# Mamba block with SwiGLU: residual sums on TensorE, one float32r selection pass, another order of jobs

**Profile.** The page is one execution under the profiler, slowest core; times in us unless marked ns, Lnnn a source line. Parts: engine busy times, 40 slices in busy tenths (PEclk is TensorE's granted clock), DMA queues, the critical chain, the costliest instruction groups (busy, mean ns, idle before and its releaser), DMA issues.

```text
span 608.5 us, 5732 instructions
## 1 busy us (share of the span) xinstructions
PE 425.8 (70%) x1477; PEld 172.9 (28%) x1477; DVE 534.5 (88%) x582; ACT 355.9 (58%) x594; POOL 398.3 (65%) x176
## 2 busy tenths in 40 slices
PE   4898586786598595887598695887597694467353
PEld 3332121322232241323232241322242241113142
DVE  4779997989998998989998999989998999999822
ACT  2675874496547675496547775497537774443221
POOL 5588597567776777576776688566776688575000
PEclk9988886997988987987988787987988787777756
DMA  8084044300660044400560043400660044400000
GB/s 213 2 180 98 0 89 95 93 1 1 137 152 5 1 99 80 114 0 0 138 151 4 0 97 93 103 0 0 138 155 0 0 99 92 103 1 0 17 1 18
DMA packets 27360, 39.11 MB, mean 64 GB/s; under 512 B 3816, under 2 KB 10056, under 8 KB 27344
## 3 DMA queue, kind: packets, MB, share of 16 engines
q1 hardware_dynamic: 25424, 38.51, 28.0%
q10 hardware_dynamic: 1920, 0.42, 0.4%
HBM read 3.27 MB, written 2.10 MB: 9 GB/s over the span
## 4 chain that ended last, share of the span: by engine, by line
DVE 37%; issue 22%; POOL 16%; PE 10%; ACT 7%; SPq 4%; DMA 3%; DVEq 1%; POOLq 0%; ACTq 0%
DVE state L904 19%; POOL prod L742 11%; DVE weighted L913 9%; SPq L326 4%; DMA du_rep<-z_wm 2%; PE dense_ps L449 2%; DVE g L920 1%; POOL rs L762 1%; ACT decay_ps L554 1%; DVE g_act L955 1%; PE dense_ps L447 1%; PE y_ps L427 1%; ACT L578 1%; ACT x L565 1%; DVE g_act L951 1%
## 5 line engine op out<-in xcount | busy, mean ns | idle before, releaser
L904 DVE TENSOR_TENSOR_SCAN state<-decay_ps,prod 128x512 f32<-128x512 f32 x256 | 299.2, 1208 | 32.1 <-ACT decay_ps L554 16.7
L742 POOL TENSOR_TENSOR prod<-du_rep,b_rep 128x2048 f32<-128x2048 f32 x63 | 284.8, 4530 | 41.5 <-DVE state L904 35.7
L554 ACT ACTIVATE decay_ps<-delta_rep,a_neg 128x512 f32<-128x512 f32 x252 | 169.8, 687 | 74.6 <-DVE state L904 74.2
L913 DVE TENSOR_TENSOR weighted<-state,c_ps 128x2048 f32<-128x2048 f32 x64 | 146.4, 2287 | 2.7 <-DVE state L904 0.6
L416 PE MATMUL c_ps<-xd,pick 96*128 96x512 f32 x128 | 84.4, 747 | 86.3 <-DVE weighted L913 86.3
L427 PE MATMUL y_ps<-weighted,gather 128*32 128x512 f32 x512 | 87.2, 760 | 6.4 <-DVE weighted L913 6.4
L762 POOL TENSOR_TENSOR rs<-ve,powm 128x4 f32<-128x4 f32 x16 | 16.2, 1012 | 104.5 <-ACT nm L560 104.5
L447 PE MATMUL dense_ps<-h_t,tap_t 128*128 128x512 f32 x128 | 58.9, 604 | 6.5 <-ACT h_t L599 6.5
L416 PEld LDWEIGHTS c_ps<-xd,pick 96*128 96x128 f32 x128 | 25.0, 222 | 120.0 <-DVE weighted L913 111.9
L559 ACT ACTIVATE ve<-mv 128x4 f32<-128x4 f32 x16 | 3.3, 206 | 71.4 <-DVE mv L939 44.1
L746 POOL TENSOR_TENSOR z_wm<-z_e,z_wm 128x512 f32<-128x512 f32 x15 | 18.7, 1269 | 30.3 <-ACT z_wm L622 25.3
(11 more groups left out here) (125 smaller groups left out, 550.0 us busy)
## 6 DMA issues: line engine op xcount, KB each, us to landing
du_rep<-z_wm SPq DMA_DIRECT2D x64, 256.0 KB, 5.0
delta_rep<-z_ln SPq DMA_DIRECT2D x64, 256.0 KB, 4.8
out_dram<-y_out SPq DMA_DIRECT2D x8, 256.0 KB, 4.6
state<-L_attn_in_proj_w_in ACTq DMA_DIRECT2D x1, 256.0 KB, 4.1
x_all<-L_attn_x_in SPq DMA_DIRECT2D x1, 256.0 KB, 4.5
weighted<-L_ffn_w_gate_in SPq DMA_DIRECT2D x1, 192.0 KB, 10.7
weighted<-L_ffn_w_up_in SPq DMA_DIRECT2D x1, 192.0 KB, 4.3
weighted<-L_ffn_w_down_in SPq DMA_DIRECT2D x1, 192.0 KB, 5.1
```

Of the source, the lines that this page charges most:

```text
L554: A(decay_ps[n % DECAYS][:, :], decay_ps[n % DECAYS][:, :] if spread_first else delta_rep[:, h, c, :], ACT.Exp, scale=a_neg[:, col:col + 1 ...
L742: TT(prod[quad % 2][:, :, :], du_rep[:, h, :, :], b, ALU.mult).then_inc(prod_ready, 1)
L904: dve.tensor_tensor_scan(state[:, n % BLOCKS, :], decay_ps[n % DECAYS][:, :], prod[n // BLOCKS % 2][:, n % BLOCKS, :], 0.0, ALU.mult, ALU. ...
L913: TT(weighted[quad % 2][:, :, :], state[:, :, :], c_ps[:, :].unsqueeze(1).broadcast_to([P, BLOCKS, T]), ALU.mult).then_inc(weighted_ready, 1)
```

**Old kernel.**

| what | value |
|---|---|
| median of 3 runs | 611.58 us (610.78 to 611.78) |
| the profiled execution, time | 610.23 us |
| its span in the trace | 608.5 us |
| PE busy | 425.8 us (70%) |
| DVE busy | 534.5 us (88%) |
| ACT busy | 355.9 us (58%) |
| POOL busy | 398.3 us (65%) |
| chain that ended last | DVE 37%, issue 22%, POOL 16%, PE 10%, ACT 7% |

**Task.**

```python
h = x * jax.lax.rsqrt(jnp.mean(x * x, axis=-1, keepdims=True) + 1e-05) * norm_w
xs, res = jnp.split(h @ in_proj_w.T, 2, axis=-1)          # 256 each
u = _silu(causal depthwise convolution of xs, 4 taps, + conv_b)
delta, Bm, Cm = jnp.split(u @ x_proj_w.T, [64, 80], axis=-1)   # 64, 16, 16
delta = jax.nn.softplus(delta @ dt_proj_w.T + dt_proj_b)
deltaA = jnp.exp(jnp.einsum('bld,dn->bldn', delta, A))
deltaB_u = (delta * u)[..., None] * Bm[:, :, None, :]
state = dA * state + dBu        # scan along the 512 rows, per (256 channels x 16 states)
y = jnp.einsum('bdn,bn->bd', state, c)
attn = ((y + u * D) * _silu(res)) @ out_proj_w.T + x_copy
x = _layernorm(x + attn)
x = _layernorm(x + (_silu(x @ wg.T) * (x @ wu.T)) @ wd.T)  # int32 weights / 127
```

**Patch.** Both residual sums become matmuls that accumulate in PSUM (`twice` is two times the identity), and ScalarE copies the sums out. The normalised rows go through gate and up as one float32 matmul instead of two float32r ones. Rows B and C of the projection are computed twice, in partitions 64 to 95 and 96 to 127; the upper copy is replaced by the remainder of its float32r rounding, and one float32r matmul selects and adds both. `state` has two buffers. The small layernorm operations move from ScalarE to GpSimd, the final normalisation into the next batch but one, and jobs and steps get another order. The loop keeps four of the batches' iterations; two more are written out.

```diff
-        PLAN = [["C", "S", "h", "xs0", "proj"],
-                ["C", "S", "xs1", "res0"],
-                ["C", "res1", "S", "xd"],
-                ["C", "S", "z0", "z1", "x1"],
-                ["C", "S", "gate0", "up0", "gate1", "up1", "gate2"],
-                ["C", "S", "up2", "b0", "b1"],
-                ["C", "S", "down0", "down1", "b2", "b3"],
-                ["C", "S"]]
+        PLAN = [["h", "C", "S", "xs0", "proj"],
+                ["C", "S", "xs1"],
+                ["S", "C"],
+                ["res0", "res1", "xd", "S", "z0", "z1", "C"],
+                ["S", "x1", "C", "gate0", "up0", "up1", "gate1", "gate2"],
+                ["C", "b0", "up2", "b1", "S"],
+                ["C", "down", "b2", "S"],
+                ["b3", "C", "S"]]
...
+        ACT_AT = {"hx": 0, "y": 7, "h": 1, "r1": 7, "silu": 11, "xd": 12, "x1n": 16, "z": (15, 15), "x1": 17,
+                  "ze": 17, "zw": 19, "zwm": 20, "ln": 20, "gate": (19, 20, 23), "b": (24, 28, 29, 29), "down": 28}
+        DVE_AT = {"combine": (17, 2), "stats1": 9, "gate": (19, 21, 22), "up": (21, 22, 23), "stats2": 29}
+        POOL_AT = {1: [], 2: [], 3: ["norm1"], 4: [], 5: ["low", "error0", "error1", "soften0"], 6: ["scale0"],
+                   7: ["soften1"], 8: ["scale1", "norm2"]}
...
-                mm(c_ps[:, :], pick[:, CHUNKS + quad % CHUNKS, :], xd[it.now][:, :], start=True, stop=True
+                mm(c_ps[:, :], pick[R:, CHUNKS + quad % CHUNKS, :], bc[it.now][R:, :], start=True, stop=True
...
-                    last = mm(ps[:, :], pick[:, n, :], xd[it.next][:, :], start=True, stop=True)
+                    if n == (1 if it.k0 == -1 else 0):
+                        it.wait(pe, low_ready, 1, 1, 1)
+                    last = mm(ps[:, :], pick[R:, n, :], bc[it.next][R:, :], start=True, stop=True)
...
-                            last = mm(ps[:, i * P:(i + 1) * P], g[:, h, i * P:(i + 1) * P],
-                                      out_t[:, h, :], start=(h == 0), stop=(h == HALVES - 1))
+                            mm(ps[:, i * P:(i + 1) * P], g[:, h, i * P:(i + 1) * P], out_t[:, h, :],
+                               start=(h == 0), stop=False)
...
+                        last = mm(ps[:, i * P:(i + 1) * P], twice[:, :], xk, start=False, stop=True)
...
-                    mm(ps[:, :], w, x1_hi[:, :], start=True, stop=False)
-                    last = mm(ps[:, :], w, x1_lo[:, :], start=False, stop=True)
+                    last = mm(ps[:, :], (gate_t if kind == "gate" else up_t)[:, n, :], x1_t[:, :], start=True, stop=True)
...
+                        last = mm(ps[:, i * P:(i + 1) * P], ident[:, :], x1[:, i, :], start=False, stop=True)
...
+            def take_xd(it):
...
+                it.wait_full(act, "xd")
+                it.wait(act, low_ready, 1, 0, 1)
+                A(xd[:, :], it.ps("xd")[:, :], ACT.Copy).then_inc(xd_ready, 1)
+                it.take(A(bc[it.next][R:, :], it.ps("xd")[R:, :], ACT.Copy), "xd")
...
+                if it.done and step == at["y"]:
+                    normalise(it, -2, y_out[it.now], y_out[it.now], rs2, nmr2, shift2_ready).then_inc(y_ready, 1)
+                if it.outs and step == at["r1"]:
+                    it.wait_full(act, "proj")
+                    it.take(A(r1[:, :, :], it.ps("proj")[:, :].rearrange("p (i m) -> p i m", m=M), ACT.Copy), "proj")
...
+                if it.outs and step == at["down"]:
+                    act.wait_ge(y_free[it.next], 16 + 16 * ((it.k0 - 1) // 2) + 8 * it.ahead)
+                    it.wait_full(act, "down")
+                    it.take(A(y_out[it.next][:, :, :], it.ps("down")[:, :].rearrange("p (i m) -> p i m", m=M),
+                              ACT.Copy), "down")
...
+            def low(it, quad=0):
...
+                it.wait_taken(pool, "xd")
+                TT(bc[it.next][XC:, :], xd[XC:, :], bc[it.next][XC:, :].bitcast(f32), ALU.subtract).then_inc(low_ready, 1)
...
+                TT(ve[:, :], mv[:, :, 1], epsm[:, :], ALU.add)
+                TT(nm[:, :], mv[:, :, 0], minus[:, :], ALU.mult).then_inc(ve_ready, 1)
...
-                    if it.ins and quad == 5:
-                        error(it, 0)
-                        error(it, 1)
-                    if it.ins and quad == 6:
-                        soften(it, 0)
-                        scale_u(it, 0)
-                    if it.ins and quad == 7:
-                        soften(it, 1)
...
-                it.wait(dve, weighted_ready, QUADS, 0, n // BLOCKS)
+                if n % BLOCKS == 0:
+                    it.wait(dve, weighted_ready, QUADS, 0, n // BLOCKS - 1)
...
-                dve.tensor_tensor_scan(state[:, n % BLOCKS, :], decay_ps[n % DECAYS][:, :],
+                dve.tensor_tensor_scan(state[n // BLOCKS % 2][:, n % BLOCKS, :], decay_ps[n % DECAYS][:, :],
...
-                        it.take(STT(out=r1[:, :, :], in0=xk, scalar=2.0,
-                                    in1=it.ps("proj")[:, :].rearrange("p (i m) -> p i m", m=M),
-                                    op0=ALU.mult, op1=ALU.add), "proj")
...
-                        it.take(TT(x1_lo[:, :], it.ps("x1")[:, :], x1_hi[:, :].bitcast(f32), ALU.subtract), "x1")
...
-                        it.take(STT(out=r2[:, 2 * n:2 * n + 2, :],
-                                    in0=it.ps(f"down{n}")[:, 0:2 * M].rearrange("p (i m) -> p i m", m=M),
-                                    scalar=SILU2, in1=x1[:, 2 * n:2 * n + 2, :],
-                                    op0=ALU.mult, op1=ALU.add), f"down{n}")
```

More of the change, by code:

```diff
@@ L119, in room @@
             return cut
-        cut = room(state[:, :, :])
+        cut = room(state[0][:, :, :])
         in_raw = cut(P, 2 * HALVES * M).rearrange("p (c m) -> p c m", m=M)
@@ L158, in mamba_swiglu_postln @@
         y_ps = pb("y_ps")
-        dense_ps = [pb(f"dense_ps{i}") for i in range(3)]
+        dense_ps = [pb(f"dense_ps{i}") for i in range(DENSE)]
         ld_x0 = sem("ld_x0")
@@ L187, in mamba_swiglu_postln @@
         hx_ready = sem("hx_ready")
-        full = [sem(f"full{i}") for i in range(3)]
-        taken = [sem(f"taken{i}") for i in range(3)]
+        full = [sem(f"full{i}") for i in range(DENSE)]
+        taken = [sem(f"taken{i}") for i in range(DENSE)]
+        xd_ready = sem("xd_ready")
+        low_ready = sem("low_ready")
         z_step = sem("z_step")
@@ L262, in __init__ @@
                 earlier = [n for k in range(-1, k0) for n in jobs_of(k)]
-                self.before = [sum(BANK[n] == b for n in earlier) for b in range(3)]
+                self.before = [sum(BANK[n] == b for n in earlier) for b in range(DENSE)]
             def count(self, each, batch, n):
@@ L334, in iteration @@
                     halves = [value(it.count(HALVES, 1, h + 1)) for h in range(HALVES)]
-                if it.outs:
-                    done, row = value(it.count(1, -1, 1)), value((it.k0 - 1 + it.ahead) * T)
+                if it.done:
+                    done, row = value(it.count(1, -2, 1)), value((it.k0 - 2 + it.ahead) * T)
+                if it.done:
+                    rows = y_rows[row:row + T, :] if isinstance(row, int) else y_rows[bass.ds(row, T), :]
+                    sp.wait_ge(y_ready, done)
+                    sp.dma_start(rows.rearrange("(i t) m -> t i m", t=P), y_out[it.now][:, :, :]
+                                 ).then_inc(y_free[it.now], 16)
                 if it.ins:
@@ L472, in job @@
                     if name == "gate0":
-                        it.wait(pe, x1_hi_ready, 1, -1, 1)
                         it.wait_taken(pe, "x1")
-                    w = (gate_t if kind == "gate" else up_t)[:, n, :]
-                    mm(ps[:, :], w, x1_hi[:, :], start=True, stop=False)
-                    last = mm(ps[:, :], w, x1_lo[:, :], start=False, stop=True)
+                    last = mm(ps[:, :], (gate_t if kind == "gate" else up_t)[:, n, :], x1_t[:, :], start=True, stop=True)
                 elif kind == "down":
                     it.wait_taken(pe, f"up{HID - 1}")
-                    for i in range(2):
+                    for i in range(TILES):
                         for b in range(HID):
-                            last = mm(ps[:, i * P:(i + 1) * P], g_act[:, b, (2 * n + i) * P:(2 * n + i + 1) * P],
-                                      down_t[:, b, :], start=(b == 0), stop=(b == HID - 1))
+                            mm(ps[:, i * P:(i + 1) * P], g_act[:, b, i * P:(i + 1) * P], down_t[:, b, :],
+                               start=(b == 0), stop=False)
+                        last = mm(ps[:, i * P:(i + 1) * P], ident[:, :], x1[:, i, :], start=False, stop=True)
                 last.then_inc(full[BANK[name]], 1)
@@ L555, in exp_decay, with normalise @@
                   ACT.Exp, scale=a_neg[:, col:col + 1]).then_inc(decay_ready, 1)
[L557 to L563, removed]
+            def normalise(it, batch, dst, src, rs, nmr, shift_ready):
+                it.wait(act, shift_ready, 1, batch, 1)
                 for i in range(TILES):
```

(100 more changed lines are left out.)

188 lines of the change are left out of this document (105 added, 83 removed).

**Outcome.** The edit saved 3.1% of the run time.

The changed kernel takes 592.33 us (median of 4 runs, 589.94 to 592.75); the kernel before took 611.18 us beside it. The ratio is 0.969, with a 95% interval of 0.9654 to 0.9725: 18.9 us or 3.1% faster. The profiled execution took 592.75 us, with a span of 591.0 us.

The account below looks back on a forecast made before the run. The prediction took VectorE to bound the steady state, busy for 88% of the span. Its sum, 611.6 - 15 - 5 - 7 + 4 = 588.6, was rounded to 588 us, range 573 to 603.

Parts of the forecast that it names:

- VectorE's removed work, 15 us: On VectorE: residual sums and the normalised rows' remainder, 17.3 us together, leave it; about 15 us count as gain.
- The second state buffer, 5 us: VectorE's scans start behind a weighting without its completion: 3.1 us of waits saved, perhaps 2 us of pipelining besides.
- GpSimd's products, 7 us, by delta's copies leaving before du: Earlier softplus pieces on GpSimd let delta's copies leave before du is ready, saving some 7 of 9.9 us scan waits.
- TensorE stays off the path: TensorE gets less selection work and more residual work, and stays off the path; no time was counted for it.
- 4 us given back on ScalarE: Three more ScalarE copies a batch (14 us in all) and Ln ahead of the second tanh, partly relieved: 4 us net lost.
- Head and drain about unchanged: The kernel's start and its end after the last batch were to take about the same time as before.

**Why the prediction was right, and where its terms were wrong.**

The forecast was 588 us with a range of 573 to 603 (its sum gives 588.6); 592.33 us were measured. Direction and size hold, and so does the main idea: VectorE sets the pace of the steady state, and work taken off it shortens every batch. Its single terms fared worse than their sum.

The main cause: a full batch, from one product `g` of VectorE to the same product of the next batch, fell from 68.4 to 64.8 us. VectorE works 2.2 us less in it, because the two residual sums and the split of the normalised rows have left it. With these put back the kernel took 602.8 us, 10.4 us more, and a full batch 66.4 us. The other 2.0 us a batch (68.4 to 66.4) are shorter waits, and no run takes them apart: in the six full batches the scans waited 24.0 us before and 10.2 us after, for decays from ScalarE 12.9 and 8.9, for products from GpSimd 6.0 and 1.4; waits of the gate products for tanhs took 6.1 us of this back.

Two conditions are shown. TensorE's selections of B and C became cheap (115.8 us busy before, 58.1 us after), which makes room for the sums that left VectorE: with the selections alone back in float32 the kernel took 638.8 us, 46.5 us more and 28 us slower than before the change. And in the new order Ln has to stand ahead of the second tanh: with Ln between the second and the third, and delta's first half later on GpSimd, the kernel took 603.2 us; with the latter alone 594.1 us, so Ln's place carries 9.1 us. That is no gain over the kernel before, where Ln stood behind all three tanhs and no gate product of a full batch waited. These losses overlap and are not to be added up.

- *VectorE's removed work, 15 us.* Right in kind, somewhat large: putting it back cost 10.4 us net. In the traces it is 11.3 us: 9.6 in the six full batches and 3.8 in the first and the last, less 2.1 that the drain won.
- *The second state buffer, 5 us.* Wrong as a term: with one buffer the six full batches took 389.05 instead of 388.95 us and the whole 2.2 us more. The pause after a weighting is absorbed in waits for decays and products that come right behind it.
- *GpSimd's products, 7 us, by delta's copies leaving before du.* The waits fell as forecast, from 9.9 to 3.0 us, but not by that road: with delta late again the full batches lost nothing, and only the second batch waited 4.3 us. What the traces show instead, and no run tested: before the change the small layernorm operations stood ahead of the next batch's first product on GpSimd and waited for ScalarE (2.7 us a batch); now they stand behind it.
- *TensorE stays off the path.* This step failed. TensorE's total is the same (425.8 and 426.2 us), but ScalarE now copies its sums out of PSUM, in one queue with the decays, so a late matmul delays a scan. Float32 selections, about 10 us of TensorE work a batch, lengthened a batch by 6.8 us.
- *4 us given back on ScalarE.* The second tanh does wait behind Ln, 1.0 us a batch; in the six full batches the gate products wait 6.1 us, and nothing before. That the decays come less late in this stretch holds too: one wait a batch behind ScalarE's SiLUs fell from 1.5 to 2.0 us to 0.46 us, but no run shows which of the moves did it.
- *Head and drain about unchanged.* This step failed too: the first batch takes 3.4 us more and the drain 3.1 us, more than the 4 us between 588 and 592. The first scan began 4.6 us later. One GpSimd selection beside VectorE's scalings accounts for 1.9 us, which came back when it was moved. Another 1.3 us arise between VectorE's relu of the second half of delta (`z_pos`) and the first scan, 5.3 us before and 6.6 us after: by the trace a selection of B waits there for the PSUM bank of z1 (the projection of that second half), and delta's spreading over partitions stands behind it in TensorE's queue. No run tests that, and the last 1.4 us stay open. In the drain it is mostly gate and up as float32: the first gate matmul to the first down matmul took 10.0 us after and 6.6 us before, and with VectorE's work put back, gate and up in float32r again, the drain was 2.1 us shorter. The drain's timeline after, with TensorE at its lower clock (granted 0.50) until 574.3 us:

```profile
569.08 2.05 PE L495 MATMUL dense_ps<-x_t,gate_t 128*128 128x512 f32 x2 [0.78 <-ACT x_t L656]
...
570.92 3.59 PE L495 MATMUL dense_ps<-x_t,up_t 128*128 128x512 f32 x4
...
574.34 1.89 PE L495 MATMUL dense_ps<-x_t,gate_t 128*128 128x512 f32 x4
...
579.06 0.91 PE L500 MATMUL dense_ps<-down_t,g_act 128*128 128x128 f32 x6 [1.15 <-DVE g_act L994]
```

That the forecast lay so close is in part luck. VectorE's work brought 11.3 us in the traces where 15 were forecast. All the rest of the change was to bring 5 + 7 - 4 = 8 us; it brought 12.9 us in the seven later batches, by waits that fell elsewhere than forecast, and lost 6.7 us at the two ends, for which the sum had no term.

**What to carry to other kernels.**

When work leaves the limiting engine, ask which queue takes it over and what stands behind it there: a copy on the engine that also feeds the scans ties them to TensorE, and then TensorE's time counts although its share is 72%. Cost head and drain by themselves: work that hides in the loop stands bare there. A wait that shrinks after a change is a clue to its cause and no proof; putting one piece back tells. But a piece put back into a new order is not in its old surroundings: what it costs there need not be what moving it won.

**What the hardware showed that was not expected.**

**A GpSimd operation holds a VectorE one.** One of the eight 128x128 scalings on VectorE took 3.53 us instead of 0.28 us (8.11 to 11.64 us), while GpSimd's selection ran for 3.01 us beside it (8.08 to 11.09 us); with the selection moved all eight took 1.89 us. The Trainium skill, in "SBUF — State Buffer", section "Who interferes with whom", says that the two engines share a port pair as a lock for a whole instruction, and lists tensor_scalar among the VectorE operations that can need it. The trace agrees: the scaling began 0.03 us after the selection and ended 0.55 us after it.

**What float32 costs on TensorE.** In the drain, at the lower clock (granted 0.50 in both stretches), a float32r pass of 512 columns starts 0.42 to 0.43 us after the one before it, in the kernel before:

```profile
589.99 0.63 PE L477 MATMUL dense_ps<-x_lo,gate_t 128*128 128x512 f32 x1
590.41 0.63 PE L476 MATMUL dense_ps<-x_hi,up_t 128*128 128x512 f32 x1
```

After the change a float32 product is two instructions, which start 0.86 us apart (570.92 and 571.78 us). So one float32 product costs as much as four float32r passes, and twice the split that it replaced. The Trainium skill, in "FP8 and Floating Point Precision", section "TensorE Precision Notes", gives four passes for true float32. The trace agrees, by 2 x 0.86 to 0.43 us.

**TensorE's clock moves a batch.** In the batch that took 66.68 us the mean granted clock was 0.78, in its neighbour of 64.16 us 0.82. In the first the down projection began while TensorE was still at 1.2 GHz (granted clock 0.50 from 218 to 224 us; a selection pass just ahead took 0.79 us) and took 5.9 us; in the second TensorE was back at 2.4 GHz (granted clock 1.00 from 288.2 to 292.2 us; 0.50 us) and it took 3.9 us. In the first VectorE then waited 1.57 us for the copied sum and 1.26 us for a decay; in the second it did not wait for the sum, and 0.31 us for the decay. TensorE had been idle for 1.1 to 2.5 us, waiting for gate products, some 8 us earlier in both.
